# Two attentions in flight on one core: copies and a rectifier moved from ScalarE to VectorE, adapter weights padded to full size

## The diff under test

In steps 4 and later VectorE, and no longer ScalarE, copies the projected queries out of PSUM (steps 4 to 6, two copies each) and computes the adapter's rectifier (steps 4 to 9, once each). In steps 5 to 7 VectorE copies attention 2's transposes of the first two groups. The adapter's two weights, its first bias and its hidden tile are 128 wide where they were 32; GpSimd clears them once at the start, and the first two adapter loads wait for that.

```diff
-        aw1 = [sb(f"aw1_{i}", [P, A]) for i in range(2)]
-        ab1 = [sb(f"ab1_{i}", [A, 1]) for i in range(2)]
-        aw2 = [sb(f"aw2_{i}", [A, D]) for i in range(2)]
+        aw1 = [sb(f"aw1_{i}", [P, P]) for i in range(2)]
+        ab1 = [sb(f"ab1_{i}", [P, 1]) for i in range(2)]
+        aw2 = [sb(f"aw2_{i}", [P, D]) for i in range(2)]
...
-        hA = sb("hA", [A, P])
+        hA = sb("hA", [P, P])
...
+        full_from = HG
...
+            for s in range(2):
+                g.memset(aw1[s][:, :], 0.0).then_inc(wide_done, 1)
+                g.memset(ab1[s][:, :], 0.0).then_inc(wide_done, 1)
+                g.memset(aw2[s][:, :], 0.0).then_inc(wide_done, 1)
...
# TensorE
-                mm(b_adapt[0:A, 128:256], aw1[a % 2][:, :], x2T[:, :], start=True, stop=True).then_inc(f1_mm, 1)
+                mm(b_adapt[:, 128:256], aw1[a % 2][:, :], x2T[:, :], start=True, stop=True).then_inc(f1_mm, 1)
...
# ScalarE
-                    if c2 is not None:
+                    if c2 is not None and not (g < 2 and step < B):
                         evac_probs(1, c2, g)
-                    if pn is not None and g < 2:
+                    if pn is not None and g < 2 and step < full_from:
                         evac_q(pn, g)
...
-                    if a is not None and g == 0:
+                    if a is not None and g == 0 and step < full_from:
                         act.wait_ge(f1_mm, 5 * a + 2)
-                        a_(hA[:, :], b_adapt[0:A, 128:256], ACT.Relu, bias=ab1[a % 2][:, :]).then_inc(hA_done, 1)
+                        a_(hA[:, :], b_adapt[:, 128:256], ACT.Relu, bias=ab1[a % 2][:, :]).then_inc(hA_done, 1)
...
# VectorE
+            def evac_q(b, half):
+                dve.wait_ge(proj_done, 6 * b + 1 + half)
+                if b >= 2:
+                    dve.wait_ge(scores[0], NG * (b - 1))
+                v.tensor_scalar(q1[b % 2][:, 4 * half:4 * half + 4, :], b_proj[:, :].rearrange("p (c k) -> p c k", c=4),
+                                float(DH1) ** -0.5, None, ALU.mult).then_inc(qv_evac, 1)
+
+            def evac_probs2(b, g):
+                m = b * NG + g
+                dve.wait_ge(pT_psum[1], m + 1)
+                if m >= 4:
+                    dve.wait_ge(pv_done[1], m - 3)
+                v.tensor_copy(probT[1][m % 4][:, :, :],
+                              probT_bank(1, m)[:, :].rearrange("p (h k) -> p h k", h=HG)).then_inc(pT_done[1], 1)
...
                         v.tensor_copy(x2T[:, :], b_adapt[:, 0:P]).then_inc(x2T_done, 1)
+                    if pn is not None and g < 2 and step >= full_from:
+                        evac_q(pn, g)
                     if pn is not None and g >= 2:
                         evac_k(pn, g - 2)
...
                         gate_max(1)
+                    if c2 is not None and g < 2 and step < B:
+                        evac_probs2(c2, g)
                     if n2 is not None:
                         rowmax(1, n2, g)
                         if g:
                             inverse(1, n2, g - 1)
+                    if a is not None and g == 0 and step >= full_from:
+                        dve.wait_ge(f1_mm, 5 * a + 2)
+                        v.tensor_scalar(hA[:, :], b_adapt[:, 128:256], ab1[a % 2][:, :], 0.0,
+                                        ALU.add, ALU.max).then_inc(hA_done, 1)
```

More of the change, by code:

```diff
@@ L179, in build_program @@
         id_done, const_done, pad_done, xbo_done = sem("id_done"), sem("const_done"), sem("pad_done"), sem("xbo_done")
+        wide_done = sem("wide_done")
         pool_chain, dve_chain = sem("pool_chain"), sem("dve_chain")
@@ L332, in load_adapter @@
                     sp.wait_ge(u_done, b - 1)
+                else:
+                    sp.wait_ge(wide_done, 3 * (b + 1))
                 row = lambda w: w[bass.ds(n, 1), :]
-                sp.dma_start(aw1[s][:, :], ad_w1[bass.ds(n, 1)].rearrange("n h a -> (n h) a")).then_inc(ld_ad[s], 16)
-                sp.dma_start(aw2[s][:, :], ad_w2[bass.ds(n, 1)].rearrange("n a h -> (n a) h")).then_inc(ld_ad[s], 16)
-                sp.dma_start(ab1[s][:, :], row(ad_b1).rearrange("n a -> a n")).then_inc(ld_ad[s], 16)
+                sp.dma_start(aw1[s][:, 0:A], ad_w1[bass.ds(n, 1)].rearrange("n h a -> (n h) a")).then_inc(ld_ad[s], 16)
+                sp.dma_start(aw2[s][0:A, :], ad_w2[bass.ds(n, 1)].rearrange("n a h -> (n a) h")).then_inc(ld_ad[s], 16)
+                sp.dma_start(ab1[s][0:A, :], row(ad_b1).rearrange("n a -> a n")).then_inc(ld_ad[s], 16)
                 sp.dma_start(ab2[s][:, :], row(ad_b2).broadcast_to([P, D])).then_inc(ld_ad[s], 16)
```

## The program it belongs to

```python
c  = cond(x, itype)            # two picked experts and three shared ones, mixed by a gate
x2 = x + attention1(c)         # 16 heads of 64, output through Wo, plus bo
h  = relu(x2 @ W1[lang] + b1[lang]) @ W2[lang] + b2[lang]     # adapter: 128 -> 32 -> 128
u  = layernorm(x2 + h) * gamma[lang] + beta[lang]
u  = u + attention2(layernorm(u) * ln1)                       # causal, 16 heads of 8
u  = u + moe(layernorm(u) * ln2)                              # 8 experts, top 2
out = x2 + u
```

## Where the time went without the edit

| | before |
|---|---|
| median of 3 runs | 347.5 us (347.38 to 347.61) |
| profiled execution, its own time | 348.27 us |
| span in the profile | 346.4 us |
| TensorE busy | 318.7 us (92%) |
| VectorE busy | 194.7 us (56%) |
| ScalarE busy | 192.6 us (56%) |
| GpSimd busy | 125.1 us (36%) |
| granted TensorE clock, mean | 0.994 of full speed |

### One profiled run, no edit

How to read it: one execution, slowest core, us unless ns; L and a number is a source line. 1 busy time by engine, 2 the same in 40 slices (tenths; PEclk the granted TensorE clock), 3 DMA queues, 4 the chain that set the end, 5 groups by cost and what they waited for, 6 DMA issues and landing times.

```text
span 346.4 us, 7573 instructions
## 1 busy us (share of the span) xinstructions
PE 318.7 (92%) x2524; PEld 248.3 (72%) x2524; DVE 194.7 (56%) x622; ACT 192.6 (56%) x689; POOL 125.1 (36%) x177
## 2 busy tenths in 40 slices
PE   7999999989999999998999999879898798889896
PEld 7456965764788877776777776658796686769786
DVE  1722225523334494858668586686855776654662
ACT  1221223154673747478596785995858568864132
POOL 3020200001222245456546555567444474243130
PEclk9999999999999999999999999999999899999999
DMA  4996670420006612314141230411304023000000
GB/s 130 288 339 212 165 241 1 137 86 0 2 0 227 123 29 62 82 47 84 32 98 27 60 65 20 107 36 48 70 2 109 7 65 67 0 18 0 3 15 17
DMA packets 51298, 27.05 MB, mean 78 GB/s; under 512 B 26428, under 2 KB 47804, under 8 KB 51132
## 3 DMA queue, kind: packets, MB, share of 16 engines
q1 hardware_dynamic: 50828, 26.49, 28.5%
q10 hardware_dynamic: 432, 0.08, 0.1%
HBM read 21.97 MB, written 3.67 MB: 74 GB/s over the span
## 4 chain that ended last, share of the span: by engine, by line
PE 69%; DVE 13%; ACT 7%; issue 7%; POOL 2%; DMA 1%; DVEq 0%; ACTq 0%
PE bank L623 8%; PE bank L559 6%; PE bank L659 6%; PE bank L805 6%; PE pair L641 5%; PE bank L683 5%; PE bank L573 4%; PE bank L535 4%; PE pair L785 3%; PE bank L539 3%; PE bank L626 3%; PE bank L785 3%; ACT sw L956 2%; DVE eT L1180 2%; PE bank L674 2%
## 5 line engine op out<-in xcount | busy, mean ns | idle before, releaser
L442 POOL TENSOR_TENSOR prob<-prob,rinv 128x512 f32<-128x512 f32 x32 | 33.3, 1042 | 88.0 <-DVE rinv L1158 88.0
L956 ACT ACTIVATE prob<-pair,negmax 128x128 f32<-128x128 f32 x128 | 45.0, 364 | 12.6 <-DVE negmax L1149 12.5
L966 ACT ACTIVATE probT<-bank 128x512 f32<-128x512 f32 x60 | 35.9, 598 | 6.9 <-PE bank L659 6.8
L1149 DVE TENSOR_REDUCE negmax<-pair 128x2 f32<-128x256 f32 x64 | 24.1, 418 | 26.2 <-PE pair L641 25.9
L805 PE MATMUL bank<-hid_all,xTw 128*128 128x128 f32 x256 | 35.2, 283 | 0.0
L805 PEld LDWEIGHTS bank<-hid_all,xTw 128*128 128x128 f32 x256 | 32.6, 196 | 2.3 <-issue 1.1
L985 ACT ACTIVATE xTw<-pair 128x512 f32<-128x512 f32 x18 | 10.8, 598 | 28.1 <-PE pair L785 25.1
L1235 DVE SCALAR_TENSOR_TENSOR sT<-bank,wtok,sT 128x128 f32<-128x128 f32 x64 | 19.3, 343 | 12.3 <-PE bank L805 11.9
L956 ACT ACTIVATION_READ_ACCUMULATOR prob<-pair,negmax 128x1 f32 x128 | 26.0, 203 | 0.0
L442 POOL TENSOR_TENSOR sw<-sw,rinv 128x512 f32<-128x512 f32 x16 | 16.7, 1044 | 21.7 <-DVE rinv L1158 21.5
L979 ACT ACTIVATE v<-bank 128x512 f32<-128x512 f32 x16 | 9.6, 602 | 26.3 <-PE bank L626 26.3
(11 more groups left out here) (186 smaller groups left out, 738.2 us busy)
## 6 DMA issues: line engine op xcount, KB each, us to landing
ew<-in_L_cond_expert_wi SPq DMA_DIRECT2D x8, 512.0 KB, 4.0
ew<-in_L_cond_expert_wo SPq DMA_DIRECT2D x8, 512.0 KB, 5.7
k_dram<-pieces SPq DMA_DIRECT2D x24, 96.0 KB, 1.7
ew<-q_dram SPq DMA_DIRECT2D x24, 96.0 KB
ew<-k_dram SPq DMA_DIRECT2D x24, 96.0 KB
hid_all<-in_L_ffn_w SPq DMA_DIRECT2D x1, 1024.0 KB, 4.8
ew<-edge SPq DMA_DIRECT2D x4, 224.0 KB
sw<-in_L_cond_share_wi SPq DMA_DIRECT2D x3, 256.0 KB, 5.2
```

Source lines behind the costliest of these rows:

```text
L442: g.tensor_tensor(part, part, rinv[t][b % 2][:, heads].unsqueeze(2).broadcast_to([P, HG, P]), ALU.mult).then_inc(norm_done[t], 1)
L956: last = a_(prob[t][b % 2][:, head, :], shown, ACT.Exp, bias=negmax[t][b % 2][:, head:head + 1], accum_out=rowsum[t][b % 2][:, head:head + 1])
L966: a_(probT[t][m % held][:, :, :], probT_bank(t, m)[:, :], ACT.Copy).then_inc(pT_done[t], 1)
L1149: v.tensor_reduce(largest.rearrange("p (c o) -> p o c", o=2)[:, o, :], half_score[:, o, :].rearrange("p (c k) -> p c k", c=2), AX.X, ALU.m ...
```

## On the chip

Run time went down by 0.56%.

| | before | after |
|---|---|---|
| median, 15 runs each | 347.5 us (345.91 to 349.3) | 345.27 us (344.14 to 347.46) |
| ratio, 95% interval | | 0.9944 [0.9923, 0.9966] |
| median of the runs with the full TensorE clock (mean granted clock 0.998 or more) | 346.06 us (12 of 35 runs made beside the experiments) | 344.30 us (7 of 15) |
| median of the runs at a mean of 0.993 to 0.998 | 347.61 us (16 of 35) | 345.85 us (7 of 15) |
| span of the profiled execution | 346.4 us | 342.5 us |

The change made the kernel faster, by 1.76 us between runs of the same full clock (346.06 less 344.30).

What follows compares the result with a forecast made beforehand. TensorE was taken to bound the kernel, busy 21.8 and 21.9 of about 23.3 us in steps 5 and 6. Minus 1.2, minus 0.2, plus 0.6 gave 0.8 us faster, 346.7 us; range 345.2 to 348.4 us.

Steps and rivals of the forecast that it cites:

- the padding: Adapter's products on the chain: about 0.25 us in a step, counting in perhaps five of eight steps, 1.2 us faster.
- step 7: Step 7, which has no queries to copy, gains 0.1 to 0.3 us; minus 0.2 in the sum.
- steps 5 and 6: VectorE's delay against TensorE's shorter gap: near zero, 0 to 0.3 us slower each; plus 0.6 in the sum.
- ScalarE's relief of 2.7 us a step is mostly off the path: Work taken off ScalarE, 2.7 us a step, was said to lie mostly off the path; no term in the sum.
- TensorE's gap: Idle 0.47 us before the transposes at 200.34, waiting for ScalarE's copy; some 0.3 to 0.4 us can go.
- VectorE's row maximum: Row maximum at 199.49, behind queries and transposes of about 1.4 us: starts 0.3 to 0.5 us later, the step's rest too.
- strongest way to slower: VectorE's delay reaches the end of each of steps 4 to 7 at 0.5 us, padding hidden behind waits: 349.0 us.

## Looking back

### Why the prediction was right on the time and wrong on its source

Forecast were 346.7 us and a gain of 0.8 us: 1.2 from the padding, 0.2 from step 7, less 0.6 in steps 5 and 6. Measured were 345.27 us, and a gain of 1.76 us between runs with the full TensorE clock (346.06 to 344.30 us). The direction was right and the time lies just inside the range of 345.2 to 348.4 us, but that is luck: the largest term, the padding, was worth 0.36 us at most, work that the forecast held to be mostly off the path brought 1.1 us, and between runs of the same clock the gain is over twice the forecast one.

**The main cause is the rectifier, in steps 8 and 9 only.** There ScalarE alternates between the experts' gelu and the exponentials and loads a table (1.28 us) in between. In step 8 its queue ran copy, wait for the adapter's product (0.44 us), rectifier (0.36 us), load, exponentials; in step 9 the same without the wait. With the rectifier on VectorE the load starts as soon as the copy ends. With the rectifier of those two steps alone moved, the kernel before went from 346.06 to 344.91 us, 1.15 us; with the rectifier alone put back, the changed kernel went from 344.30 to 345.41 us, 1.11 us. In the trace of the kernel with those two alone moved, 0.79 us is saved in step 8 and 0.44 us in step 9. The step of the prediction that failed is "ScalarE's relief of 2.7 us a step is mostly off the path". For the rectifier it was true of steps 4 to 7, where putting it back changed no step by more than 0.02 us. It did not hold in steps 8 and 9, for which the forecast had no term of their own: there TensorE waits for ScalarE, 0.98 us before the third group's transposes of step 8, which fell to 0.18 us with those two rectifiers moved and nothing else, and 1.27 us before the third group's of step 9, which fell to 0.83 us.

**The padding counted in too few steps.** The prediction gave it about 0.25 us in perhaps five of eight steps, 1.2 us. The size was right where it counted, 0.26 us in step 2, but it counted in hardly any other: alone it gave 0.10 us more in step 9, cost 0.07 to 0.13 us in each of steps 4 to 8, and made the kernel 0.20 us slower (346.26 us); on top of the moved copies it made it 0.36 us faster (345.77 to 345.41 us). A product that makes way 0.20 us sooner only makes TensorE wait longer where the next instruction waits for ScalarE: in step 5 with the padding alone the gap before the transposes behind the adapter's second product was 0.69 us where it had been 0.46.

**The copies came close.** Steps 5 and 6 were put at 0 to 0.3 us slower each (the sum took the upper end of both), step 7 at 0.1 to 0.3 faster. Alone they measured -0.25, +0.31 and -0.34 us, so that step 5 came out the other way. In step 6 it went as argued: TensorE's gap shrank from 0.47 to 0.26 us (0.21 us, where 0.3 to 0.4 were forecast), but VectorE's row maximum came 0.32 us later within the step, and the step ended 0.32 us later. In step 5 the row maximum of the second group was late by as much (11.11 against 10.79 us behind the output product of step 4), but VectorE had idle time behind it, 0.47 us before the next maximum in the trace of before; step 6 has the normalisation for the router in that place, and no such gap. That this is why the two steps differ is read from the traces and was not tested by itself. The forecast's strongest way to slower, half a microsecond in each of four steps, makes 349.5 us and not the 349.0 that it gave; no step lost more than 0.32 us.

In the order copies, padding, rectifier the whole gain splits into 0.29, 0.36 and 1.11 us; in another order the padding's share is another, as its 0.20 us of loss alone shows. The medians over all runs differ by 2.23 us, more than the 1.76 us, as more of the changed kernel's runs kept the full clock (7 of 15, against 12 of 35 of the kernel before); whether the change does that stays open.

### What to carry to other kernels

Look at what stands ahead of a table load in ScalarE's queue: a small operation that waits for another engine there delays the load and all behind it, and costs its wait as well as its work, 0.80 us here in step 8 for a rectifier of 0.36 us, and still 0.44 us in step 9, where it did not wait. When work moves between engines, read each stage it moves in, not one that stands for all: the same move was worth 0.8 us in one step and nothing in four others. In these traces work moved onto VectorE cost a step only where VectorE had no idle time left between it and the next thing it must deliver.

### What the runs showed of the hardware that was not expected

With the padding alone, the rectifier of 128 partitions in place of 32 went along with longer records of its neighbours on ScalarE. The rectifier itself had a median of 387 ns in place of 343, and over steps 4 to 7 the exponentials of attention 1 had a mean of 432 ns in place of 362, although they start at the same spacing of 0.34 us. In the records the durations creep up from one operation to the next while ScalarE runs without a pause; in the kernel before they are back at 0.34 us behind the one on 32 partitions. With the copies moved, ScalarE pauses more often, and there the width made no difference: the mean was 396 ns with the rectifier on 128 partitions and 395 ns with it on 32. With the padding alone those steps lost 0.07 to 0.13 us each; that the longer exponentials caused it was not tested by itself.
